# Attention layers of a fused four-layer kernel: the row parts made at the layer's start, a group's first weight half split ahead of the exponentials

## The chip, the cores and the metric

One Trainium2 chip; the kernel runs on 8 NeuronCores. Each core computes its own 128 of the 1,024 rows (two batches of 64) and nothing is exchanged between cores. The metric is the device time in microseconds (us) of the slowest core. Engines: PE (TensorE, matmuls), DVE (VectorE), ACT (ScalarE), POOL (GpSimd), SP (SyncE, which here issues the weight loads).

## What is computed

Eight blocks, each `x = x + block(layernorm(x))`, on x of 16 x 64 x 512 in fp32:

```python
x = x + _L0_xattn_ref(ctx, _layernorm(x), ctx)      # softmax over features, then a clustered linear layer
x = x + _L0_ffn_ref(_layernorm(x), ...)
x = x + _L1_xattn_ref(_layernorm(x), ctx, Wq, Wk, Wv, Wo, q_norm_w, k_norm_w)   # layer "a1"
x = x + _L1_ffn_ref(_layernorm(x), ...)             # ranked low-rank linear
x = x + _L2_xattn_ref(_layernorm(x), ctx, ctx, mask, Wq, Wk, Wv, Wo)            # layer "a2", rotary
x = x + _L2_ffn_ref(_layernorm(x), ...)             # gated feed-forward
x = x + _L3_xattn_ref(_layernorm(x), ctx, ctx)      # linear attention
x = x + _L3_ffn_ref(_layernorm(x), ...)             # 4-bit gated feed-forward
```

The change is in the two large attention layers. Both have 32 query heads and 8 key-value heads of 128 features, in 8 groups of 4 query heads. In L1 the keys are the 64 context rows and the 64 own rows of a batch (128 keys), and queries and keys are normalised to unit mean square; in L2 the keys are the 64 context rows, and queries and keys are rotated, the scores go through tanh and a mask. Softmax, values and the output projection follow, summed over the groups.

## The kernel before

`attention(m, rotary, n, layer, beside, keys)` builds both layers: `rotary=False` is a1, `rotary=True` is a2. A layer is a loop over the 8 groups g. The order of the steps is one list, `schedule`, written out by hand; every engine walks the same list (`run`) and has a function for the steps in which it takes part. So an entry's place in the list orders it on its own engine only, and semaphores join the engines. The steps of a group:

- `q_first`, `q` (PE): the query product, in two halves over k, each with its own 512 KB piece of weights.
- `kv` (PE, ACT, DVE): in a1 the product for keys and values, ACT squares (L935) and copies values (L936), DVE reduces the squares (L1041), runs a chain of small operations for 1/sqrt (L99 to L109) and scales queries (L1047) and keys (L1051). In a2 DVE rotates keys made earlier (L1033 to L1037).
- `use_q`: in a1 ACT squares the queries (L925); in a2 DVE multiplies by cos and sin (L1022 to L1024) and POOL adds the products (L894).
- `turn_q`, `turn_k` (PE transposes L1156, L1164; ACT copies L943, L949/L952).
- `scores` (PE L1175, then in a1 DVE maximum and its negative L1065, L1066, four ACT exponentials L966, DVE reciprocal L1068 and multiplication L885, shared with POOL's L885).
- `turn_p`, `heads`, `project` (PE L1186, L1203, L1212; ACT L980; DVE L1077).

From group 2 on (`NATIVE = 2`) a weight piece of the query product, and in a1 of the key-value product too, is used in two parts: ACT rounds it to fp32r (`Stream.high`, L197), DVE subtracts to get the rest (`Stream.low`, L203), and PE runs three faster products (L61, L62, L63) in place of one fp32 product. The steps are `high_first`/`low_first` for the first half of the query weights and `high_rest`/`low_rest` for the other pieces; at group g they work for group g + 2. Three buffers hold the parts, so ACT waits in `high` until PE has used the part three before. The rows need the same two parts: `xh` by ACT (L920 or L927, with `kvh` L929 in a1) and `xl` by DVE in `low_x` (L1086, with `kvl` L1089 in a1).

In a1 a group g of the loop is ordered: turn_q, turn_k, q_first(g+1), scores, q(g+1), use_q(g+1), high_first(g+2), low_first(g+2), kv(g+1), turn_p, high_rest(g+2), project(g-1), heads, low_rest(g+2). The weights come through eight buffers; SP loads piece n once piece n - 8 is used.

Of the kernel before, what the change touches and what calls it, by code (L numbers as in the profile page):

```python
# [21 lines left out]
ACT = mybir.ActivationFunctionType  # L22
# [9 lines left out]
BATCHES = P // C  # L32
# [721 lines left out]
def attention(m, rotary, n, layer, beside, keys=None):  # L754
# [44 lines left out]

    splits = lambda step, g: g < GROUPS and g >= NATIVE and step in (("q_first", "q") if rotary else ("q_first", "q", "kv"))  # L800
    queries = lambda g: [("q_first", g), ("q", g)]
    schedule = [("kv", 0), *queries(0), ("use_q", 0)] if rotary else [*queries(0), ("use_q", 0), ("kv", 0)]

    if rotary:
        schedule += [("q_first", 1), ("turn_q", 0), ("turn_k", 0), ("scores", 0), ("q", 1), ("use_q", 1), ("kv", 1), ("turn_p", 0),
                     ("high_first", 2), ("high_rest", 2), ("low_x", 0), ("low_first", 2), ("heads", 0), ("low_rest", 2)]
    else:
        schedule += [*queries(1), ("turn_q", 0), ("turn_k", 0), ("use_q", 1), ("scores", 0), ("high_first", 2), ("low_x", 0), ("low_first", 2),
                     ("kv", 1), ("turn_p", 0), ("high_rest", 2), ("heads", 0), ("low_rest", 2)]
    for g in range(1, G):  # L810
        schedule += [("turn_q", g), ("turn_k", g)]
        schedule += [("q_first", g + 1)] if g + 1 < G else []
        schedule += [("scores", g)]
        schedule += [("q", g + 1), ("use_q", g + 1)] if g + 1 < G else [("project", g - 1)]
        schedule += [("high_first", g + 2), ("low_first", g + 2)] if not rotary else []
        schedule += [("kv", g + 1)] if g + 1 < G else []

        schedule += [("keys_turn", 0)] if g + 1 == G else []
        schedule += [("project_first", g - 1)] if rotary and g + 1 < G else []
        schedule += [("turn_p", g)]  # L820
        schedule += [("high_first", g + 2), ("high_rest", g + 2), ("low_first", g + 2)] if rotary else [("high_rest", g + 2)]
        schedule += [("keys_exp", 0)] if g + 2 == G else []
        schedule += [("project_rest" if rotary else "project", g - 1)] if g + 1 < G else []
        schedule += [("heads", g), ("low_rest", g + 2)]
        schedule += [("keys", 0)] if g + 3 == G else []
# [79 lines left out]
    def scalar(act):  # L905
        if not rotary:
            act.wait_ge(m.s_xT, turned(layer))
            for b in range(BATCHES):
                act.activation(kvT[:, :, b, 1, :], m.xT[:, :, b * C:(b + 1) * C], ACT.Copy).then_inc(s_kvT, 1)

        def highs(steps, g):
            for step in steps:
# [3 lines left out]
        def use_q(g):  # L916
            if rotary:
                if g == 0:
                    act.wait_ge(m.s_xT, turned(layer))
                    act.activation(m.xh[:, :, :], m.xT[:, :, :], ACT.Copy).then_inc(m.s_xh, 1)  # L920
            else:
                act.wait_ge(s_q, base + g + 1)
                if g:
                    act.wait_ge(s_kn, base + g)
                act.activation(sq[:, 0:HG, :], q_ps[g][:, :].rearrange("p (h d) -> p h d", h=HG), ACT.Square).then_inc(s_sq, 1)  # L925
                if g == 0:
                    act.activation(m.xh[:, :, :], m.xT[:, :, :], ACT.Copy).then_inc(m.s_xh, 1)  # L927
                    act.wait_ge(s_kvT, 2 * BATCHES)
                    act.activation(kvh[:, :, :, :, :], kvT[:, :, :, :, :], ACT.Copy).then_inc(m.s_xh, 1)  # L929

        def kv(g):
            if not rotary:
# [68 lines left out]
    def vector(ve, order):  # L1001
# [9 lines left out]
        half = HD // 2  # L1011
        low, high = slice(0, half), slice(half, HD)

        def use_q(g):
            if rotary:

                src = q_ps[g][:, :].rearrange("p (h d) -> p h d", h=HG)
                wide = lambda table, c: table[:, c].unsqueeze(1).broadcast_to([P, HG, c.stop - c.start])
                ve.wait_ge(s_q, base + g + 1)
                if g:  # L1020
                    ve.wait_ge(s_qn, base + g)
                ve.tensor_tensor(qa[:, :, :], src, wide(cosq, slice(0, HD)), ALU.mult)  # L1022
                ve.tensor_tensor(qb[:, :, low], src[:, :, high], wide(sinq, low), ALU.mult)
                ve.tensor_tensor(qb[:, :, high], src[:, :, low], wide(sinq, high), ALU.mult).then_inc(s_rot, 1)  # L1024
# [29 lines left out]
        def scores(g):  # L1054
# [8 lines left out]
            else:  # L1063
                ve.wait_ge(s_s, base + g + 1)
                order.link(ve.tensor_reduce(mx[:, :], s_ps[:, :].rearrange("p (j k) -> p j k", j=4), AX.X, ALU.max))  # L1065
                ve.tensor_scalar(nb[:, :], mx[:, :], -1.0, None, ALU.mult).then_inc(s_nb, 1)  # L1066
                ve.wait_ge(s_e, base + g + 1)
            ve.reciprocal(rt[:, :], tot[:, :]).then_inc(s_rt, 1)  # L1068
            ve.wait_ge(s_rt, base + g + 1)
# [2 lines left out]
        def heads(g):  # L1072
# [2 lines left out]
                ve.wait_ge(s_wo, base + g)  # L1075
            src = o_ps[:, :].rearrange("p (b h r) -> p b h r", b=BATCHES, h=HG)
            ve.tensor_copy(o[:, :, :, :].rearrange("p h b r -> p b h r"), src).then_inc(s_oc, 1)  # L1077

        def lows(steps, g):
            for step in steps:  # L1080
                if splits(step, g):
                    m.stream.low(ve, *pieces(step, g))

        def low_x(_):
            ve.wait_ge(m.s_xh, 3 if rotary else 1)
# [892 lines left out]
```

## Time and profile before

| | |
|---|---|
| time, three runs | 396.17 (median), 422.52, 393.88 us |
| time of the profiled execution | 394.54 us |
| its span (slowest core, 6) and that of the others | 392.7 us; 385.5 to 390.3 us |
| PE busy / PE weight load | 339.1 us (86%) / 228.6 us (58%) |
| DVE / ACT / POOL busy | 237.3 (60%) / 148.0 (38%) / 69.6 (18%) us |
| chain that ended last | PE 62%, DVE 22%, ACT 9%, issue 4% |

The span runs from the first to the last instruction of the slowest core; the time of that execution is 1.84 us longer. Layer a1 runs from about 66 to 187 us of the span, a2 from about 199 to 290 us. A PE that is shown busy is not at its peak, since matmuls overlap. The chain is followed back from the last instruction, at each step to what released it.

### The profile page before, as it was taken

How to read it: one execution, taken by the hardware profiler on the slowest of the kernel's cores; microseconds unless marked ns; L12 is line 12 of the kernel's file. 1: busy time of each engine (PE TensorE's matmuls, PEld its weight loads, DVE VectorE, ACT ScalarE, POOL GpSimd, SP SyncE). 2: the span in 40 equal slices, each digit the busy share in tenths (PEclk: the TensorE clock that was granted, in tenths of full speed). 3: DMA queues.
4: the chain of work that ended last, by engine and by line, in shares of the span. 5: the costliest groups of instructions: out<-in, count | busy, mean ns of one | idle time of the engine just before them, and what ended most of it. 6: DMA issues, size and time to landing. Idle time of an engine off the chain costs nothing.

```text
span 392.7 us, 5445 instructions; the slowest of 8 cores (385.5 to 392.7 us)
## 1 busy us (share of the span) xinstructions
PE 339.1 (86%) x1835; PEld 228.6 (58%) x1835; DVE 237.3 (60%) x664; ACT 148.0 (38%) x378; POOL 69.6 (18%) x114
## 2 busy tenths in 40 slices
PE   0898779885999999988876999999889998699976
PEld 0697636574688667745433656665534544478754
DVE  5658644347777876653456677777240437377884
ACT  2545112252664466420114243333211110677761
POOL 2410000010111011100013111111000000177871
PEclk9999998986999999999998899999999998999997
DMA  7990236728599999995460987767447600000000
GB/s 205 233 309 13 59 111 181 216 101 228 118 291 263 246 257 300 285 243 171 163 211 15 274 284 227 222 218 223 146 111 212 220 0 0 2 2 2 4 0 28
DMA packets 20251, 62.77 MB, mean 160 GB/s; under 512 B 2858, under 2 KB 3754, under 8 KB 20216
## 3 DMA queue, kind: packets, MB, share of 16 engines
q1 hardware_dynamic: 18312, 56.84, 45.6%
q0 software_dynamic: 1904, 5.51, 9.1%
q8 instruction: 17, 0.28, 0.3%
q14 instruction: 18, 0.15, 0.2%
HBM read 67.58 MB, written 0.26 MB: 173 GB/s over the span
## 4 chain that ended last, share of the span: by engine, by line
PE 62%; DVE 22%; ACT 9%; issue 4%; POOL 1%; DMA 1%; DVEq 0%; ACTq 0%
PE bank L1212 10%; PE bank L55 7%; PE bank L1175 4%; PE bank L1793 4%; PE bank L1203 3%; PE bank L61 3%; PE bank L1807 3%; PE bank L843 3%; PE bank L63 3%; PE bank L62 3%; PE bank L1156 3%; PE bank L1440 2%; PE bank L675 2%; ACT sb_probs L966 2%; DVE sb_weights_low L203 2%
## 5 line engine op out<-in xcount | busy, mean ns | idle before, releaser
L1212 PE MATMUL bank<-sb_weights,sb_heads 128*128 128x512 f32 x128 | 58.7, 594 | 0.8 <-DVE sb_heads L1077 0.8
L885 POOL TENSOR_TENSOR sb_probs<-sb_probs,sb_a_rtotal 128x256 f32<-128x256 f32 (+1 forms) x16 | 10.8, 673 | 196.1 <-DVE sb_a_rtotal L1068 196.1
L203 DVE TENSOR_TENSOR sb_weights_low<-sb_weights,sb_weights_high 128x1024 fp32r<-128x1024 f32 x30 | 36.0, 1218 | 4.0 <-ACT sb_weights_high L197 4.0
L1212 PEld LDWEIGHTS bank<-sb_weights,sb_heads 128*128 128x128 f32 x128 | 23.1, 190 | 21.7 <-issue 20.1
L55 PE MATMUL bank<-sb_weights,sb_x_normed_turned 128*128 128x512 f32 (+1 forms) x80 | 33.5, 570 | 2.1 <-ACT sb_x_normed_turned L273 2.1
L197 ACT ACTIVATE sb_weights_high<-sb_weights 128x1024 fp32r<-128x1024 f32 x30 | 30.5, 1061 | 0.0
L943 ACT ACTIVATE sb_qT<-bank 128x512 f32<-128x512 f32 x16 | 9.6, 598 | 45.6 <-PE bank L1156 45.6
L1727 DVE SCALAR_TENSOR_TENSOR sb_f_gate_up<-bank,sb_f_scales,sb_f_gate_up 128x128 f32<-128x128 f32 x56 | 19.4, 346 | 10.8 <-ACT sb_f_gate_up L1672 9.1
L55 PEld LDWEIGHTS bank<-sb_weights,sb_x_normed_turned 128*128 128x128 f32 x80 | 14.8, 190 | 17.2 <-issue 12.9
L61 PE MATMUL bank<-sb_weights_high,sb_x_turned_high 128*128 128x512 f32 x48 | 22.0, 458 | 1.0 <-DVE sb_weights_low L203 1.0
L1175 PEld LDWEIGHTS bank<-sb_kT,sb_qT 128*128 128x128 f32 x128 | 18.0, 207 | 5.5 <-ACT sb_qT L943 4.3
L1793 PE MATMUL bank<-sb_f_x_part,sb_f_w 128*128 128x128 bf16 x336 | 21.1, 219 | 0.0
L1175 PE MATMUL bank<-sb_kT,sb_qT 128*128 128x128 f32 (+1 forms) x128 | 18.1, 288 | 3.4 <-ACT sb_qT L943 1.7
L1793 PEld LDWEIGHTS bank<-sb_f_x_part,sb_f_w 128*128 128x128 bf16 x336 | 19.2, 98 | 1.3 <-issue 0.7
L63 PE MATMUL bank<-sb_weights_high,sb_x_turned_low 128*128 128x512 f32 x48 | 19.9, 414 | 0.0
L62 PE MATMUL bank<-sb_weights_low,sb_x_turned_high 128*128 128x512 f32 x48 | 19.7, 411 | 0.0
L1156 PE MATMUL bank<-sb_ident,sb_q_rows 128*128 128x128 f32 x64 | 11.4, 305 | 9.6 <-DVE sb_q_rows L1047 8.2
L966 ACT ACTIVATE sb_probs<-bank,sb_a_nbias 128x128 f32<-128x128 f32 x32 | 11.3, 366 | 22.1 <-DVE sb_a_nbias L1066 22.1
L843 PE MATMUL bank<-sb_weights,sb_ctx_turned_own 128*128 128x256 f32 x64 | 16.2, 412 | 2.3 <-issue 2.3
L1750 DVE SCALAR_TENSOR_TENSOR sb_probs<-bank,sb_f_down_scales,sb_probs 128x128 f32<-128x128 f32 x52 | 16.8, 342 | 2.4 <-PE bank L1807 2.4
L1156 PEld LDWEIGHTS bank<-sb_ident,sb_q_rows 128*128 128x128 f32 x64 | 7.3, 150 | 16.6 <-DVE sb_q_rows L1047 11.8
L1635 POOL TENSOR_TENSOR sb_qT<-sb_qT 128x256 f32<-128x256 f32 x7 | 5.1, 726 | 65.1 <-ACT sb_qT L1681 65.1
(295 smaller groups left out, 713.4 us busy)
## 6 DMA issues: line engine op xcount, KB each, us to landing
sb_weights<-in_a_w SPq DMA_DIRECT2D x80, 512.0 KB, 5.7
sb_f_w<-in_f_w POOLq DMA_DIRECT2D x7, 768.0 KB, 10.4
sb_weights<-in_f_down SPq DMA_DIRECT2D x5, 512.0 KB, 4.7
sb_weights<-in_f_gate SPq DMA_DIRECT2D x4, 512.0 KB, 4.9
sb_weights<-in_f_up SPq DMA_DIRECT2D x4, 512.0 KB, 4.3
sb_weights<-in_c_w SPq DMA_DIRECT2D x2, 512.0 KB, 10.2
sb_weights<-in_r_w SPq DMA_DIRECT2D x2, 512.0 KB, 7.3
sb_l_x_twice<-in_x SPq DMA_DIRECT2D x3, 256.0 KB, 4.8
```

The source lines that it names most:

```text
L55: last = pe.matmul(ps, m.xT[:, k, :], w[:, i * width:(i + 1) * width], start=(k == 0), stop=(k == KT - 1))
L61: pe.matmul(ps, x[0], w[0], start=start, stop=False)
L62: pe.matmul(ps, x[0], w[1], start=False, stop=False)
L63: return pe.matmul(ps, x[1], w[0], start=False, stop=stop)
L197: act.activation(self.hi[k % HIGH][:, :], self.raw[n % RAW][:, :], ACT.Copy).then_inc(self.s_high, 1)
L203: ve.tensor_tensor(self.lo[k % HIGH][:, :], self.raw[n % RAW][:, :], self.hi[k % HIGH][:, :].bitcast(F32), ALU.subtract).then_inc(self.s_l ...
L843: last = pe.matmul(m.ps[bank][:, c], m.ctxT_own[:, k, :], w[:, k * KV:(k + 1) * KV], start=(k == 0), stop=(k == KT - 1))
L1156: last = pe.transpose(qT_ps[:, h * P:(h + 1) * P], qn[:, h, :], m.ident[:, :])
L1175: last = pe.matmul(s_ps[:, at * KEYS:(at + 1) * KEYS], qT[:, b, 2 * hp:2 * hp + 2, :].rearrange("p h r -> p (h r)"), kT[:, 0, b * C:(b + 1 ...
L1212: last = pe.matmul(y_ps[:, :], o[:, h, :, :].rearrange("p b r -> p (b r)"), w[:, c], start=(g == 0 and h == 0), stop=(g == G - 1 and h == ...
L1727: gate = ve.scalar_tensor_tensor(a, g_ps[u][:, g * P:(g + 1) * P], sgu[:, 0, t, g:g + 1], a, ALU.mult, ALU.add)
L1793: last = pe.matmul(ps[u][:, g * P:(g + 1) * P], w[:, t, c:c + P], xp[i][:, g, :], start=(i == 0), stop=(i == PARTS - 1))
```

## The change

The place of four kinds of steps in the order is changed; no operation is added or removed.

- `low_x` becomes the first step of a1, and in a2 the step behind `use_q` of group 0. Before it stood between the halves of group 2.
- In a1 ACT makes `xh` and `kvh` at the start of the layer, right behind the copies into `kvT`; before behind the squares of group 0's queries.
- In a1 `high_first(g+2)` moves from behind `use_q(g+1)` to the place between `q_first(g+1)` and `scores(g)`; for group 0 to the place right ahead of `scores(0)`. In a2 `high_first(2)` moves to the place right behind `scores(0)`, for that one group.
- In a1 `low_first(g+2)` is no step any more. DVE does it inside `scores(g)`, behind the negative maximum and ahead of the wait for the exponentials. The same goes for group 0.

```diff
-    schedule = [("kv", 0), *queries(0), ("use_q", 0)] if rotary else [*queries(0), ("use_q", 0), ("kv", 0)]
+    schedule = [("kv", 0), *queries(0), ("use_q", 0), ("low_x", 0)] if rotary else [("low_x", 0), *queries(0), ("use_q", 0), ("kv", 0)]
 
     if rotary:
-        schedule += [("q_first", 1), ("turn_q", 0), ("turn_k", 0), ("scores", 0), ("q", 1), ("use_q", 1), ("kv", 1), ("turn_p", 0),
-                     ("high_first", 2), ("high_rest", 2), ("low_x", 0), ("low_first", 2), ("heads", 0), ("low_rest", 2)]
+        schedule += [("q_first", 1), ("turn_q", 0), ("turn_k", 0), ("scores", 0), ("high_first", 2), ("q", 1), ("use_q", 1), ("kv", 1), ("turn_p", 0),
+                     ("high_rest", 2), ("low_first", 2), ("heads", 0), ("low_rest", 2)]
     else:
-        schedule += [*queries(1), ("turn_q", 0), ("turn_k", 0), ("use_q", 1), ("scores", 0), ("high_first", 2), ("low_x", 0), ("low_first", 2),
-                     ("kv", 1), ("turn_p", 0), ("high_rest", 2), ("heads", 0), ("low_rest", 2)]
+        schedule += [*queries(1), ("turn_q", 0), ("turn_k", 0), ("use_q", 1), ("high_first", 2), ("scores", 0), ("kv", 1), ("turn_p", 0),
+                     ("high_rest", 2), ("heads", 0), ("low_rest", 2)]
     for g in range(1, G):
         schedule += [("turn_q", g), ("turn_k", g)]
         schedule += [("q_first", g + 1)] if g + 1 < G else []
+        schedule += [("high_first", g + 2)] if not rotary else []
         schedule += [("scores", g)]
         schedule += [("q", g + 1), ("use_q", g + 1)] if g + 1 < G else [("project", g - 1)]
-        schedule += [("high_first", g + 2), ("low_first", g + 2)] if not rotary else []
         schedule += [("kv", g + 1)] if g + 1 < G else []
...
             for b in range(BATCHES):
                 act.activation(kvT[:, :, b, 1, :], m.xT[:, :, b * C:(b + 1) * C], ACT.Copy).then_inc(s_kvT, 1)
+            act.activation(m.xh[:, :, :], m.xT[:, :, :], ACT.Copy).then_inc(m.s_xh, 1)
+            act.wait_ge(s_kvT, 2 * BATCHES)
+            act.activation(kvh[:, :, :, :, :], kvT[:, :, :, :, :], ACT.Copy).then_inc(m.s_xh, 1)
...
-                if g == 0:
-                    act.activation(m.xh[:, :, :], m.xT[:, :, :], ACT.Copy).then_inc(m.s_xh, 1)
-                    act.wait_ge(s_kvT, 2 * BATCHES)
-                    act.activation(kvh[:, :, :, :, :], kvT[:, :, :, :, :], ACT.Copy).then_inc(m.s_xh, 1)
...
                 ve.tensor_scalar(nb[:, :], mx[:, :], -1.0, None, ALU.mult).then_inc(s_nb, 1)
+                lows(("q_first",), g + 2)
                 ve.wait_ge(s_e, base + g + 1)
```

`lows` is moved up in `vector` without a change. The order of the pieces in the stream of weights, and with it every load, stays as it was.

## Rows read from the trace of the kernel before

**Rows 1.** Chain of waits, a1, group 2: start us, us, what.
```profile
110.77 0.70 DVE sb_a_max L1065
...
111.76 0.24 ACT sb_probs L966
...
113.75 0.96 ACT sb_weights_high L197
114.73 1.23 DVE sb_weights_low L203
115.96 0.87 DVE sb_a_mean_square L1041
...
122.34 0.91 PE bank L1175 x8
...
123.37 0.70 DVE sb_a_max L1065
```

**Rows 2.** Timeline of that group: start, duration, engine, what; in brackets idle before, and releaser.
```profile
113.30 0.18 DVE L1068 RECIPROCAL sb_a_rtotal<-sb_a_total 128x4 f32<-128x4 f32 x1 [1.63 <-ACT sb_probs L966]
...
114.90 0.38 ACT L935 ACTIVATE sb_a_squares<-bank 128x256 f32<-128x256 f32 x1 [0.20 <-PE bank L63]
...
120.09 0.66 PE L1156 MATMUL bank<-sb_ident,sb_q_rows 128*128 128x128 f32 x4 [0.50 <-DVE sb_q_rows L1047]
```

**Rows 3.** Timeline of a1, group 6, which has no weights to split for group 8.
```profile
161.20 0.69 DVE L1065 TENSOR_REDUCE sb_a_max<-bank 128x4 f32<-128x512 f32 x1
...
165.31 0.38 ACT L935 ACTIVATE sb_a_squares<-bank 128x256 f32<-128x256 f32 x1 [1.12 <-PE bank L63]
...
165.72 0.95 DVE L1041 TENSOR_REDUCE sb_a_mean_square<-sb_a_squares 128x6 f32<-128x768 f32 x1 [1.36 <-ACT sb_a_squares L935]
...
169.95 0.66 PE L1156 MATMUL bank<-sb_ident,sb_q_rows 128*128 128x128 f32 x4
```

**Rows 4.** Timeline of a1, from its start to the transposes of group 1.
```profile
70.42 0.60 ACT L925 ACTIVATE sb_a_squares<-bank 128x512 f32<-128x512 f32 x1 [3.04 <-PE bank L55]
...
74.36 0.95 DVE L1041 TENSOR_REDUCE sb_a_mean_square<-sb_a_squares 128x6 f32<-128x768 f32 x1 [8.43 <-ACT sb_a_squares L935]
...
85.50 1.10 DVE L1086 TENSOR_TENSOR sb_x_turned_low<-sb_x_normed_turned,sb_x_turned_high 128x512 fp32r<-128x512 f32 x1
...
86.46 0.38 ACT L935 ACTIVATE sb_a_squares<-bank 128x256 f32<-128x256 f32 x1 [0.60 <-PE bank L1148]
...
88.79 0.94 DVE L1041 TENSOR_REDUCE sb_a_mean_square<-sb_a_squares 128x6 f32<-128x768 f32 x1
...
93.01 1.12 PE L1156 MATMUL bank<-sb_ident,sb_q_rows 128*128 128x128 f32 x4 [4.22 <-DVE sb_q_rows L1047]
```

**Rows 5.** Windows: us, busy and count of PE, PEld, DVE, ACT, POOL, clock, DMA share, GB/s.
```profile
93.00:98.00 5.00, 4.99 (x21) 4.42 (x22) 3.15 (x4) 0.96 (x2) 0.00 (x0) 0.60 0.66 205
```

**Rows 6.** Timeline of a2, group 0 to the split product of group 2.
```profile
203.92 0.42 DVE L1024 TENSOR_TENSOR sb_a_q_sin<-bank,sb_a_sin_q 128x256 f32<-128x256 f32 x1
204.41 1.26 POOL L894 TENSOR_TENSOR sb_q_rows<-sb_a_q_cos,sb_a_q_sin 128x512 f32<-128x512 f32 x1 [27.80 <-DVE sb_a_q_sin L1024]
...
212.11 1.98 DVE L1034 TENSOR_TENSOR sb_a_k_sin<-sb_a_keys_values,sb_a_sin 128x64 f32<-128x64 f32 x1
...
212.73 1.26 POOL L894 TENSOR_TENSOR sb_q_rows<-sb_a_q_cos,sb_a_q_sin 128x512 f32<-128x512 f32 x1
...
214.46 0.68 DVE L1086 TENSOR_TENSOR sb_x_turned_low<-sb_x_normed_turned,sb_x_turned_high 128x512 fp32r<-128x512 f32 x1
...
216.38 0.77 PE L61 MATMUL bank<-sb_weights_high,sb_x_turned_high 128*128 128x512 f32 x1 [1.00 <-DVE sb_weights_low L203]
```

**Rows 7.** Groups of POOL's instructions by line and shape: count, busy us, mean ns, idle before.
```profile
L885 POOL TENSOR_TENSOR sb_probs<-sb_probs,sb_a_rtotal 128x256 f32<-128x256 f32 x8 | 6.7, 842 | 143.7 <-DVE sb_a_rtotal L1068 143.7
...
L1635 POOL TENSOR_TENSOR sb_qT<-sb_qT 128x256 f32<-128x256 f32 x7 | 5.1, 726 | 65.1 <-ACT sb_qT L1681 65.1
```

**Rows 8.** Weight buffers, window 135.8 to 136 us: the load of `a1_wq7_0`, issued at 135.87.
```profile
DMA to landing us min/median/max: 8.1/8.1/8.1
```

More of the change, by code:

```diff
@@ L1012, in vector, with lows @@
         low, high = slice(0, half), slice(half, HD)
+        def lows(steps, g):
+            for step in steps:
+                if splits(step, g):
+                    m.stream.low(ve, *pieces(step, g))
         def use_q(g):
@@ L1077, in heads @@
             ve.tensor_copy(o[:, :, :, :].rearrange("p h b r -> p b h r"), src).then_inc(s_oc, 1)
[L1079 to L1082, printed above, removed]
         def low_x(_):
```

## The prediction

> **What bounds the kernel now.** I read the spans of the cores first: the slowest is core 6 with 392.7 us, and all numbers here are of that core. Then the chain of waits through a1. One turn of a group from maximum to maximum is 12.60 us (110.77 to 123.37) [rows 1], and groups 1 to 5 are alike. The reader is to see two engines hand over in the middle of it: behind the exponentials ACT copies the high half (L197, 0.96 us), DVE subtracts the low half (L203, 1.23 us), and only then reduces the squares for the next group's 1/sqrt (L1041). So work for group g+2 stands in front of work for group g+1, on the chain. The timeline shows holes that could take it: DVE sits idle 1.63 us for the exponentials, and PE sits idle 0.50 us ahead of the transposes, for DVE [rows 2]. PE is thus nearly full, and that caps what a shorter DVE chain can give. Last I read the first group of a1, where the chain runs through both low_x operations, and its counterpart in a2.
>
> **Groups 1 to 5 of a1.** Without the half in front, L1041 waits for the squares of keys (L935), which start at 114.90, once PE has ended the product [rows 2]. Group 6 shows how that runs, since it has no group 8 to split for: L1041 starts 0.41 us behind L935, and from maximum to transposes it takes 169.95 - 161.20 = 8.75 us, with no idle time left ahead of them on PE [rows 3]. With the half it is 120.09 - 110.77 = 9.32 us [rows 1, 2]. I take the difference, 0.57 us for each of five groups: **2.9 us**. It agrees with the 0.50 us that PE idles. Bounds a group: 0 (PE's ends are modelled, it may be full already) and 0.65 us (L1041 from 115.96 to 114.90 + 0.41 = 115.31) [rows 1, 2], so 0 to 3.3 us in all.
>
> What the moved halves cost in their new places. ACT's high half has to wait for a part buffer, which PE frees with the last matmul of q_first(g+1), that is where the scores start: 122.34. It ends 0.96 us later, at 123.3. The first exponential comes 111.76 - 110.77 = 0.99 us behind the maximum's start, so at 123.37 + 0.99 = 124.36 [rows 1]; about 1.0 us is to spare and I cost it at nothing. If that cover went, each us of lateness beyond it would stand ahead of the exponentials. DVE's low half then takes 1.23 us of its 1.63 us idle time, which leaves 0.40 us [rows 1, 2]: nothing. DVE reads only SBUF there and POOL has no work. Queued behind ACT's new wait are only the exponentials; behind DVE's new wait for the high half stands the reciprocal, for which PE's turn_p and POOL's multiplication wait.
>
> The weights: the load of a1_wq7_0 is issued at 135.9 and lands 8.1 us later, at 144.0 [rows 8]. The new copy would want it at about 147.6, where that group's scores start (122.34 + 2 x 12.60) [rows 1]. Spare 3.6 us. If no load moved forward at all while the groups up to there gain 4 x 0.57 = 2.3 us, 1.3 us would be left. So no stall. SP's queue sees no new issue, only its waits end earlier; POOL's queue has the same loads in the same places.
>
> **Group 0 of a1.** L1086, L1089 and L203 go from between the probabilities and L1041. low_x runs at the layer's start, where DVE idles 8.43 us up to 74.36, and its ACT part ahead of the first query squares, where ACT idles 3.04 us up to 70.42 [rows 4]; low_first hides behind the exponentials as above. L1041 then waits for L935, which starts at 86.46; with the 0.41 us of group 6 it starts at 86.87 instead of 88.79 [rows 3, 4]: **1.9 us**. Bounds: 1.9, and 88.79 - 85.50 = 3.3 where the product of keys ends early enough for L1041 to follow the probabilities at once.
>
> **TensorE's clock.** In the idle time of 4.22 us ahead of the transposes [rows 4] the granted clock falls to half (1.2 GHz), and the work from 93 to 98 us has 0.60 of it [rows 5]. That loses 5.0 x 0.40 = 2.0 us. After the change the idle time is 4.22 - 1.92 = 2.3 us. It may be short enough to keep 2.4 GHz, or the clock falls as before and comes back as late after the work begins. Bounds -0.3 and 2.0 us; I take **0.5 us**, near the lower, as the half-used stretch ahead of the idle time stays.
>
> **a2.** Of the 1.00 us that PE idles ahead of L61, low_x is 0.60 us: DVE ran L1086 (214.46) ahead of L203 [rows 6]. With low_x gone from there L61 starts 0.60 us earlier. The high half on ACT was not what DVE waited for. In its new place low_x follows L1024 on DVE at about 204.25 us, beside POOL's L894, which starts at 204.41 and on which the transposes wait. Both read two operands in SBUF. The trace shows that such a pair does not run side by side: L1034, a 128x64 operation, takes 1.98 us, up to 214.09, and POOL's second L894 runs up to 213.99 [rows 6]. Here DVE is first, so POOL is the one to wait. Its L885 (128x256) beside DVE's takes 842 ns, against 726 ns for an operation of that size with DVE not in its way [rows 7]: 0.12 us, for a DVE operation of 0.43 us. L1086 has 0.52 us left when L894 begins. Bounds of the delay: 0 and 0.68; by proportion 0.15, and since more of L1086 is left I take 0.3 us. Net **0.3 us**, bounds -0.1 and 0.6.
>
> The Trainium skill (SBUF — State Buffer, Who interferes with whom) gives a stricter rule: the first of the two holds a shared port pair for its whole instruction and the other blocks fully. By it L894 would wait to the end of L1086, 0.52 us, and a2 would give 0.1 us. L1034 agrees with it; L885 at +0.12 us is less than it says.
>
> **Sum.** 2.9 + 1.9 + 0.5 + 0.3 = 5.6 us; span 392.7 - 5.6 = 387.1; with the 1.84 us outside it 388.9 us, against the profiled execution's 394.54. The median of the runs, 396.17, is 1.6 us above that, the lowest 0.7 us below it. The forecast is **389.0 us**.
>
> **Rivals.**
> 1. *The clock stays up in group 1 of a1.* For it: the idle time nearly halves. Against it: the clock fell with PE mostly waiting already. 5.6 - 0.5 + 2.0 = 7.1 us: 387.4. Chance 0.14.
> 2. *PE is the bound in the loop already.* For it: PE is idle only 0.50 of 12.60 us. Against: group 6. Then 2.9 us go: 391.8. Chance 0.12.
> 3. *The loads bind.* For it: a load takes 8.1 us to land. If transfers slow as they are asked for faster and let only half of the loop's gain through, 2.9 / 2 = 1.5 us goes: 390.4. Chance 0.08.
> 4. *POOL is shut out for all of low_x in a2*: L894 starts 0.52 us later, 0.2 us more than taken: 389.1. For it: L1034. Against it: L885. Chance 0.14. It is the rule of the Trainium skill's page SBUF — State Buffer.
> 5. *Slower: the high half comes late and holds up the exponentials.* Place: ACT between turn_k and L966. Up to 1.0 us late costs nothing; from 1.0 + 0.57 us late on, each group is slower than before. At 3 us late: (2.0 - 0.57) x 5 = 7 us, less the 2.7 us of the rest: 399. Against it: 3.6 us to spare at the load, and a buffer freed 2.0 us ahead of the exponentials. Chance 0.05.
> 6. *The reorder does nothing for the chain* (DVE waits for the high half as it did): only group 0's part comes, or not even that: 392 to 394.5. Chance 0.05.
>
> **Numbers.** The forecast's own case has 0.42, with 387.5 to 390.6. The range 386.4 to 392.6 holds it and rivals 1 to 4; rivals 5 and 6 and the edges are left out. 2% is about what a measurement can tell from no change; that line lies at 386.7 by the profiled execution and at 388.2 by the median. Half of rival 1 and the edge of the forecast's case reach it: faster 0.20. Slower is rival 5 alone: 0.04. Within 2%: 0.76.
>
> **What would show it.** In the changed trace: a turn of groups 1 to 5 of a1 of about 12.03 us, L1041 behind L935 by 0.4 us and no idle time ahead of L1156; L203 between L1066 and L1068 with the reciprocal not later; L197 ending ahead of the first L966; in group 0 an idle time of PE of about 2.3 us; in a2 L894's start or length grown by 0.3 us, and L61 released 0.3 us earlier in all. The prediction is wrong if the turn stays at 12.6 us, if L966 waits for L197, or if the gain shows up as idle time at the loads.

## The result, and the profile after

The change came out 0.56% faster: the ratio of the changed kernel's time to that of the kernel before, over 37 runs of each on one chip, is 0.9944, with a 95% interval of 0.9925 to 0.9963. That is 2.2 us, certain in sign, and within the 2% that a short measurement calls no change. The medians of all runs are 392.42 and 397.25 us. (Runs disturbed by a lower clock on half the chip are left out of every ratio here.) The forecast, 389.0 us, stood for 1.4% faster. So the direction was right and the size was more than twice what was measured. The question is where the rest went.

The profiled execution of the changed kernel took 389.87 us, 2.4 us below the median of its like. Its slowest core is core 6 again, with 388.1 us; the others have 384.1 to 387.1.

The loop of a1 on that core, in the timeline (start, duration, engine, line, what; in brackets the idle time before and its releaser):

```profile
105.05 1.06 ACT L197 ACTIVATE sb_weights_high<-sb_weights 128x1024 fp32r<-128x1024 f32 x1 [0.70 <-PE bank L63]
105.97 0.69 DVE L1069 TENSOR_REDUCE sb_a_max<-bank 128x4 f32<-128x512 f32 x1
...
106.78 1.22 DVE L203 TENSOR_TENSOR sb_weights_low<-sb_weights,sb_weights_high 128x1024 fp32r<-128x1024 f32 x1
106.97 0.37 ACT L965 ACTIVATE sb_probs<-bank,sb_a_nbias 128x128 f32<-128x128 f32 x1 [0.86 <-DVE sb_a_nbias L1070]
...
108.50 0.18 DVE L1073 RECIPROCAL sb_a_rtotal<-sb_a_total 128x4 f32<-128x4 f32 x1 [0.51 <-ACT sb_probs L965]
...
110.52 0.95 DVE L1045 TENSOR_REDUCE sb_a_mean_square<-sb_a_squares 128x6 f32<-128x768 f32 x1 [1.38 <-ACT sb_a_squares L934]
...
114.75 0.65 PE L1156 MATMUL bank<-sb_ident,sb_q_rows 128*128 128x128 f32 x4
...
118.04 0.69 DVE L1069 TENSOR_REDUCE sb_a_max<-bank 128x4 f32<-128x512 f32 x1
```

Lines have moved by four to five: L1069 is the maximum that was L1065, L1045 the sum of squares that was L1041, L1073 the reciprocal. This part of the plan happened as written. The high half (L197) ends 0.86 us ahead of the first exponential (forecast 1.0), the low half (L203) sits in DVE's idle time, of which 0.51 us is left [rows 2 had 1.63], and L1045 no longer follows a subtraction. From maximum to transposes it is 114.75 - 105.97 = 8.78 us (forecast 8.75, [rows 3]), PE has no idle time ahead of them, and a turn takes 118.04 - 105.97 = 12.07 us against 12.60 [rows 1].

The first two groups of the same core, in the same view, answer to [rows 4]:

```profile
67.46 0.69 DVE L1086 TENSOR_TENSOR sb_x_turned_low<-sb_x_normed_turned,sb_x_turned_high 128x512 fp32r<-128x512 f32 x1 [1.74 <-ACT sb_x_turned_high L910]
...
77.97 0.66 PE L1156 MATMUL bank<-sb_ident,sb_q_rows 128*128 128x128 f32 x4 [1.24 <-DVE sb_q_rows L1051]
...
84.81 0.95 DVE L1045 TENSOR_REDUCE sb_a_mean_square<-sb_a_squares 128x6 f32<-128x768 f32 x1 [0.77 <-ACT sb_a_squares L934]
...
89.03 1.00 PE L1156 MATMUL bank<-sb_ident,sb_q_rows 128*128 128x128 f32 x4 [1.94 <-DVE sb_q_rows L1051]
```

From transposes to transposes the first turn takes 89.03 - 77.97 = 11.06 us; on seven cores it is 11.06 to 11.07 (core 3, whose clock fell early, 12.67), against 13.49 to 13.50 on the six cores of before where the clock stayed up. That is 2.43 us, inside the bounds of 1.9 to 3.3.

So on these cores a1 gave what it should. The next table cuts every core's span at the four copies of the turned x (L273), which begin the two attention layers, the small layer r1 between them and the last stage, which is all that comes behind a2. Means of the 8 cores, in us; one execution of each kernel is profiled, and all stage times below come from such single executions:

| stage | before | after | difference |
|---|---|---|---|
| up to a1 | 64.67 | 65.07 | +0.40 |
| a1 | 122.10 | 117.02 | -5.08 |
| r1 | 9.97 | 9.97 | 0 |
| a2 | 91.96 | 92.73 | +0.77 |
| behind a2 | 100.54 | 101.38 | +0.84 |
| mean span | 389.25 | 386.17 | -3.08 |

Three things took from the gain. In a1, 1.0 us of the mean: cores 1, 2, 5 and 6 took 116.0 us, 6.1 less than before, cores 0, 3, 4 and 7 took 117.0, 118.9, 119.6 and 116.7. In a2, 0.8 us, though an edit there was meant to save 0.3. And behind a2, 0.8 us, in code that the change doesn't touch, on seven cores alike: 101.43 to 101.61 us, where seven cores of before had 100.26 to 100.45.

### The profile page after: what moved, and what is told of

Read it like the earlier page. It is cut to its first block, busy times and chain, and to the rows that moved or that the text cites. A ratio compares the mean times of both kernels' runs of the same rounds, so it can differ in the third digit from the quotient of the medians.

```text
span 388.1 us, 5445 instructions; the slowest of 8 cores (384.1 to 388.1 us)
## 1 busy us (share of the span) xinstructions
PE 338.1 (87%) x1835; PEld 226.9 (58%) x1835; DVE 236.4 (61%) x664; ACT 148.7 (38%) x378; POOL 70.2 (18%) x114
## 4 chain that ended last, share of the span: by engine, by line
PE 75%; DVE 13%; ACT 5%; issue 4%; POOL 2%; DMA 1%; DVEq 0%; ACTq 0%
PE bank L1212 15%; PE bank L55 8%; PE bank L61 5%; PE bank L62 5%; PE bank L63 5%; PE bank L1175 4%; PE bank L1203 4%; PE bank L1793 4%; PE bank L843 3%; PE bank L1807 3%; PE bank L1156 3%; PE bank L1440 3%; PE bank L675 2%; PE bank L1779 2%; PE bank L1148 2%
## 5 line engine op out<-in xcount | busy, mean ns | idle before, releaser
L1212 PE MATMUL bank<-sb_weights,sb_heads 128*128 128x512 f32 x128 | 59.8, 603 | 0.8 <-DVE sb_heads L1082 0.8
L55 PE MATMUL bank<-sb_weights,sb_x_normed_turned 128*128 128x512 f32 (+1 forms) x80 | 35.2, 592 | 2.1 <-ACT sb_x_normed_turned L273 2.1
L203 DVE TENSOR_TENSOR sb_weights_low<-sb_weights,sb_weights_high 128x1024 fp32r<-128x1024 f32 x30 | 36.0, 1217 | 0.0
L197 ACT ACTIVATE sb_weights_high<-sb_weights 128x1024 fp32r<-128x1024 f32 x30 | 30.5, 1056 | 4.8 <-PE bank L63 4.8
L61 PE MATMUL bank<-sb_weights_high,sb_x_turned_high 128*128 128x512 f32 x48 | 22.4, 466 | 0.8 <-issue 0.8
L843 PE MATMUL bank<-sb_weights,sb_ctx_turned_own 128*128 128x256 f32 x64 | 17.6, 437 | 1.9 <-issue 1.9
L843 PEld LDWEIGHTS bank<-sb_weights,sb_ctx_turned_own 128*128 128x128 f32 x64 | 14.2, 226 | 5.5 <-issue 3.2
L894 POOL TENSOR_TENSOR sb_q_rows<-sb_a_q_cos,sb_a_q_sin 128x512 f32<-128x512 f32 x8 | 10.6, 1319 | 34.8 <-DVE sb_a_q_sin L1028 34.8
L1082 DVE COPY sb_heads<-bank 128x512 f32<-128x512 f32 x16 | 10.9, 684 | 9.3 <-PE bank L1203 9.3
```

Of the source, the lines that this page charges most:

```text
L55: last = pe.matmul(ps, m.xT[:, k, :], w[:, i * width:(i + 1) * width], start=(k == 0), stop=(k == KT - 1))
L61: pe.matmul(ps, x[0], w[0], start=start, stop=False)
L197: act.activation(self.hi[k % HIGH][:, :], self.raw[n % RAW][:, :], ACT.Copy).then_inc(self.s_high, 1)
L203: ve.tensor_tensor(self.lo[k % HIGH][:, :], self.raw[n % RAW][:, :], self.hi[k % HIGH][:, :].bitcast(F32), ALU.subtract).then_inc(self.s_l ...
L843: last = pe.matmul(m.ps[bank][:, c], m.ctxT_own[:, k, :], w[:, k * KV:(k + 1) * KV], start=(k == 0), stop=(k == KT - 1))
L1212: last = pe.matmul(y_ps[:, :], o[:, h, :, :].rearrange("p b r -> p (b r)"), w[:, c], start=(g == 0 and h == 0), stop=(g == G - 1 and h == ...
```

## The experiments

**Each layer's part alone.** Does a2 lose by its own edit, or by what a1's does to it?

```
a1_only: the new order in a1, the old schedule in a2
a2_only: the old order in a1, the new schedule in a2
```

> The change in a1 alone; a2 is as in the kernel before. In the profile of the changed kernel a1 took 117.0 us in the mean of the cores against 122.1 before, the whole span only 3.1 us less. Theory A (a1's gain is real and is given back further on by TensorE's clock, which falls at other places of the program once the program ahead of them is shorter): a1 again near 117, but a2 and the stage behind a2 differ from before's 92.0 and 100.3 us although none of their instructions is changed; mean span 385.5 to 387.5. Theory B (a2's own edit gives the gain back, by POOL and VectorE getting in each other's way): a2 92.0 and the rest 100.3 as before, mean span 384.

> The change in a2 alone; a1 is as before. Theory A: L894 of group 0 is 0.3 us longer, L61 of group 2 comes 0.3 us earlier in all, a2 within 0.4 us of 92.0 and the rest 100.3; ratio 1.000. Theory B: a2 0.8 us or more above before's 92.0, as in the changed kernel's mean of 92.7.

Measured: a1_only 0.9949 [0.9868, 1.0031] and a2_only 0.9954 [0.9881, 1.0027]. Neither ratio tells much; the stages do. With a1's part alone a1 takes 116.0 to 116.1 us on cores 1, 2 and 4 (116.4 to 120.3 on the others), but a2, with its schedule as before, takes 94.38 us on average against 91.96, and the last stage 101.83 against 100.54. The mean span is 389.5 us, above theory A's 385.5 to 387.5 and no less than before's 389.25: in this execution the gain was given back whole. With a2's part alone a2 takes 91.78 and the last stage 100.30. So a2's own edit saves 0.2 us, and what a2 and the last stage lose comes from a1's part. Windows of core 2 show by what (us, busy time and count of PE, PE's weight load, DVE, ACT, POOL, granted clock, DMA share, GB/s). The kernel before, in a2:

```profile
207.00:212.00 5.00, 3.52 (x10) 1.20 (x9) 4.05 (x9) 2.67 (x5) 2.98 (x4) 1.00 0.01 3
212.00:217.00 5.00, 3.41 (x10) 2.66 (x11) 4.51 (x7) 1.15 (x3) 0.53 (x1) 0.50 0.57 91
217.00:222.00 5.00, 5.00 (x20) 3.60 (x19) 1.64 (x5) 0.80 (x2) 0.51 (x1) 0.82 0.96 270
```

The changed kernel, whose a2 starts 5.1 us earlier on this core (192.07 against 197.13):

```profile
202.00:207.00 5.00, 4.53 (x11) 1.73 (x10) 2.85 (x9) 2.85 (x5) 2.38 (x4) 0.66 0.00 0
207.00:212.00 5.00, 3.65 (x13) 2.56 (x13) 4.54 (x7) 0.98 (x3) 1.16 (x1) 0.73 0.64 96
212.00:217.00 5.00, 5.00 (x23) 3.53 (x23) 2.14 (x6) 0.80 (x2) 0.50 (x1) 0.93 1.00 329
```

On core 1 of the changed kernel:

```profile
207.00:212.00 5.00, 4.32 (x15) 3.51 (x14) 2.60 (x3) 0.77 (x2) 0.00 (x0) 0.50 0.92 168
212.00:217.00 5.00, 5.00 (x12) 3.31 (x12) 3.15 (x9) 0.80 (x2) 0.90 (x2) 0.52 1.04 408
```

With a1's part alone, core 2:

```profile
207.00:212.00 5.00, 3.43 (x11) 2.65 (x12) 4.05 (x7) 0.77 (x2) 0.06 (x1) 0.66 0.77 115
212.00:217.00 5.00, 5.00 (x18) 3.98 (x18) 1.89 (x6) 0.80 (x2) 0.51 (x1) 0.65 1.00 374
```

The reader is to see where the 0.5 (1.2 GHz) falls. Before, it lies on 212 to 217, where PE is busy 3.41 of 5 us. On core 2 of the changed kernel 202 to 207 is hit, where PE is busy 4.53 of 5, yet a2 is not longer there (91.69 us, before 92.05). The loss is on cores 1, 5 and 6: on core 1 the stretch reaches through 212 to 217, where PE has no idle time at all, and with a1's part alone it reaches into it. The work and the order of PE's instructions are the same; only where the falls lie on them has moved. In a2 the clock was low for 6.8 us on each core of before; in the changed kernel for 3.4 (core 0), 6.8 (cores 2, 3, 4, 7) and 13.6 us (cores 1, 5, 6), and a2 takes 90.74, 91.5 to 92.0 and 94.7 to 95.0 us in that order. The low stretch of before was not free either: without it a2 takes 90.23 us (before_small_fill, below), 1.7 less.

Where the main low stretch begins behind a2's start goes with the loss. On the 8 cores of before it is 14.4 to 14.9 us behind it, and in a1_only 16.9 to 17.1 on seven cores, which take 94.7 to 94.9 us; the clock is also low for longer there, 10.2 to 13.6 us in all against 6.8. On core 6 of a1_only it is 14.3 with 6.8 us in all, and a2 takes 91.77. The time since the start of the span doesn't decide it: core 0 of a1_only begins a2 at 195.2 us and takes 94.86, core 3 of before begins it at 195.5 and takes 91.85. What one such stretch costs is plainest in r1, which takes 9.97 us on every core of both kernels and 11.66 on core 3 of a1_only, whose clock is at half from 185.9 to 189.3 us:

```profile
186.00:191.00 5.00, 5.00 (x11) 2.43 (x11) 2.63 (x16) 0.39 (x2) 0.00 (x0) 0.67 0.08 33
```

**The last stage moved by hand.** If a shift alone is enough, the kernel before should lose there too when its last stage is shifted.

```diff
+        keep_running(m, pe, 1, 2)     # two dummy matmuls at the start of the last stage's first product
```

> The kernel before, with two matmuls more that nobody reads (0.86 us) at the start of the gated feed-forward layer, behind a2. Theory A (where the clock falls in the last layer depends on when the program gets there): the clock falls some 9 us ahead of the end, as it does on seven cores of the changed kernel and on one of before, and the stage behind a2 takes 100.3 + 0.86 + 1.2 = 102.4 us. Rival (the changed kernel's last layer is slower for another reason, as the order of its loads): 101.2 us.

Measured: 1.0577, all seven times between 416 and 425 us. In the profiled one six cores had a granted clock of 0.81 from about 100 to 260 us, and three of these 0.50 for 20 us more in the last stage; what brought that on is open. Only cores 2 and 3 can be read: 103.31 and 103.28 us behind a2, against 100.3. The dummies were not what I took them for. In the timeline four records stand for the two of them:

```profile
289.59 1.98 PE L259 MATMUL bank<-sb_ctx_turned_own,sb_ident 128*128 128x512 f32 x4 [0.69 <-ACT sb_x_normed_turned L273]
```

Their 1.98 us on the timeline hold a little overlap with what follows; each dummy takes 0.86 us, twice what I had planned with. Two add 1.7, and 100.3 + 1.7 = 102.0, as cores 0 and 4 show, whose clock had recovered by then (101.99 and 101.98); the other 1.3 us is one fall of the clock, at 338 to 341 us (core 2; 341 to 344 on core 3). It comes with a shift, but in another place than the changed kernel's (375 to 383), so this run is in line with the idea and doesn't settle it.

**PE kept busy in the idle stretches.** If the clock takes the gain, dummy work in idle time must bring it back, and the reorder must then show its full worth.

```diff
+        def fill(bank, n): keep_running(m, pe, bank, n)   # ahead of: turn_q 0 and 1, heads 0 (both layers),
+                                                          # scores 0 and turn_p 0 (a2), and the late down products
```

> The changed kernel with TensorE kept at work in its idle times: matmuls that nobody reads (0.43 us each) ahead of the transposes of groups 0 and 1 and of heads of group 0 in a1, at six waits of groups 0 and 1 of a2, and four of them in the 1.9 us idle time ahead of the last layer's third-last down product. If TensorE's clock is what takes a1's gain back, the clock stays at full from a1's start to the end on nearly every core, a1 takes 114.5 to 115.5 us (116.0 in the changed kernel's undisturbed cores), a2 88 to 89 (91.8 in the median), the stage behind a2 100.2 (101.5); mean span about 379 to 381, time 2% or more under before. Rival: the dummy matmuls delay the real ones and the clock falls all the same; mean span 386 or more.

> The kernel before with the same matmuls (eight in place of four in its longer idle time ahead of group 1's transposes in a1). With the clock up in both, the difference to the filled changed kernel is the worth of the reorder by itself. If the terms of the sum were right but for the clock: 2.4 + 5 x 0.57 in a1 and 0.2 in a2, so a mean span 5.5 us above the filled changed kernel, and still 3 us or so under before. If the reorder by itself gives less, the difference is smaller.

Measured: the filled changed kernel 0.9859 [0.9763, 0.9955], the filled kernel before 0.9957 [0.9925, 0.9989]. At twice their planned length the dummies overfilled: the last stage took 101.8 in both, 1.5 us more than 100.3, for no fall of the clock. The layers tell more: a1 116.1 against 122.3, a2 90.9 against 91.5 us. The mean spans, 385.3 and 390.9 us, are 5.6 apart, where the unfilled kernels are 3.1 apart, though 385.3 misses the 379 to 381 that was expected; the medians, 391.39 and 395.53, are 4.1 apart. I then halved each dummy, to 256 columns (0.43 us); the filled changed kernel also has a2's low_x ahead of the query products (x_early, below):

```diff
+        pe.matmul(m.ps[bank][:, 0:256], m.ident[:, :], m.ctxT_own[:, 0:2, :]...)   # x 2, 1, 4 in a1; 2, 1, 2, 1, 1 in a2; 4 at the end
```

> The changed kernel with a2's low halves of x ahead of its query products, and with dummy matmuls of 0.43 us in TensorE's idle stretches (a1: 2 ahead of the query transposes of group 0, 1 ahead of its heads, 4 ahead of the transposes of group 1; a2: 2, 1, 2, 1, 1 at the same kind of place; 4 ahead of the down products of the last f3 tiles). They compute nothing. The profile is read by stages between the three turns of x. Theory A (the reorder is worth what was predicted in a1, and the clock falling later, in stages of unchanged order, takes most of it back): no fall of the clock in a1, a2 or ahead of the last 2 us; a1 116.0 on cores whose weights are not late, a2 90.5, the last stage 100.3, mean span of the cores 383 (384 where two or three cores wait for weights), the time 387 to 388, 0.980 of before. Rival (clock periods are free and fall as often whatever TensorE does in these stretches): a2 92.7, last stage 101.4, time 391 to 392, 0.99. Rival (the loads of f_w in a1 are the main loss): a1 117 or more on most cores.

> The kernel before with the same small dummy matmuls (8 instead of 4 ahead of the transposes of group 1 in a1, and 3 ahead of those of group 0 in a2, where its idle stretches are longer). It is the partner of the filled changed kernel: the difference of the two is the reorder at a clock that doesn't fall. Theory A: a1 121.3 (122.1 without its one slow stretch), a2 91.1, last stage 100.3, mean span 387.5, time 391.5, 0.988 of before; so the reorder alone is worth 5.3 in a1 and 0.6 in a2, against 2.2 measured between the unfilled kernels. Rival (the reorder is worth only what the unfilled kernels show): mean span 385 to 386, within 2.5 us of the filled changed kernel.

When these were run, cores 4 to 7 of both kernels had a granted clock of 0.81 for some 15 us at a time in places common to them (about 72 to 91 and 296 to 316 us), so cores 0 to 3 are compared, and neither kernel has a ratio of its own (medians 391.06 and 397.47 us). Where no late load and no fall to half struck, a1 takes 114.6 us in the changed kernel (cores 1, 2, 3) and 119.8 to 120.0 in the one before; a2 89.62 against 90.23; the last stage 100.26 to 100.32 against 100.9 to 101.1 (0.81 from 301.5 us on). **Without the falls to half the reorder is worth 5.3 us in a1 and 0.6 in a2**, 5.9 together. Some 0.4 of it is the early low_x, which the change doesn't have; the other 5.5 us are to be held against 5.1, the sum without its term for the clock. (The mean spans, 384.10 and 389.15 us, hold what cores 4 to 7 lost and late loads too.) Both a1 are 1.4 us shorter than I expected (116.0 and 121.3): the clock had cost either more than I had allowed. That a cost of equal size stood in both is why the difference came out as forecast.

**The end alone.** Seven of eight cores of the changed kernel lose the clock from between 375 and 379 us on, one core of before did, from 384. The idle stretch of PE just before it, ahead of L1807, is 1.9 us long in both. So the stretch alone doesn't cause the fall. Nor does the stretch at a given time of the span: cores 3 and 6 of the changed kernel begin the last stage at 286.54 and 286.57 us, and core 3 keeps its clock there while core 6 loses it at 379.3.

```diff
+            if t == QT - 3:
+                pe.wait_ge(s_corrc, QT)
+                # 4 x 0.43 us of dummy matmuls, nothing else is changed
```

> The changed kernel with 4 dummy matmuls of 0.43 us in the one idle stretch of TensorE of the last stage (1.89 us ahead of the down products of the third tile from the end), and nothing else. Theory (that stretch ends TensorE's full clock some 2 us behind it on 7 of 8 cores, where it did so on one of 8 before): the last stage takes 100.3 instead of 101.5 on most cores, the clock doesn't fall before the last 2 us, mean span 385.0, time 391.2, 0.991 of before. Rival (the fall there comes from elsewhere, from where the periods happen to lie): last stage stays at 101.4 to 101.5, and the time at 392.4.

Measured: 0.9896 [0.9835, 0.9956], last stage 100.25, 100.26 and 100.30 us on cores 0, 2 and 3, and no core had a fall between 370 and 382 us. (Core 1 lost 0.6 us by a fall at 321 us, and cores 4 to 7 took 103 to 104 us with a clock of 0.81 from about 297 to 312.) Core 2 in windows, first the changed kernel, then the filled one:

```profile
374.00:379.00 5.00, 3.77 (x36) 2.78 (x37) 3.46 (x13) 1.19 (x5) 2.65 (x7) 0.76 0.01 3
379.00:384.00 5.00, 3.03 (x17) 1.83 (x14) 1.81 (x5) 0.00 (x0) 0.00 (x0) 0.84 0.07 28
```

```profile
374.00:379.00 5.00, 4.88 (x46) 3.36 (x43) 4.05 (x15) 1.97 (x8) 3.59 (x8) 1.00 0.01 3
379.00:384.00 5.00, 3.14 (x23) 1.93 (x22) 2.75 (x9) 0.27 (x1) 0.10 (x1) 1.00 0.01 2
```

That shows the cause for the last stage: fill the idle time and the 1.2 us is back. The forecast for the whole, a mean span of 385.0 and 391.2 us, was missed with 387.5 and a median of 394.36; the latter is no measure against 392.42, since on this chip the kernel before took 399.8.

**The loads.** The last 1.0 us is in a1. Core 4 of the changed kernel, group 4, in the timeline:

```profile
128.22 0.69 DVE L1069 TENSOR_REDUCE sb_a_max<-bank 128x4 f32<-128x512 f32 x1
130.63 1.06 ACT L197 ACTIVATE sb_weights_high<-sb_weights 128x1024 fp32r<-128x1024 f32 x1 [4.04 <-DMA sb_weights<-in_a_w]
131.60 0.35 ACT L965 ACTIVATE sb_probs<-bank,sb_a_nbias 128x128 f32<-128x128 f32 x1
131.72 1.23 DVE L203 TENSOR_TENSOR sb_weights_low<-sb_weights,sb_weights_high 128x1024 fp32r<-128x1024 f32 x1 [2.61 <-ACT sb_weights_high L197]
```

The high half waits 4.04 us for a load, and the exponentials stand behind it: the mechanism of rival 5. This turn takes 15.85 us, and then the clock falls as well, from 135.0 to 138.4. Cores 0 and 7 wait 3.0 and 2.7 us at the same piece, `a1_wq6_0` (the first half of group 6's query weights), and lose 1.0 and 0.8 us. It is issued at 116.0 and lands at 130.6, 14.6 us later (before: 121.1 to 128.9, 7.8 us). The DMA issues of core 4 between 95 and 135 us (engine, count, KB each, median us to landing), before and after:

```profile
sb_weights<-in_a_w SPq DMA_DIRECT2D x15, 512.0 KB, 7.6
sb_f_w<-in_f_w POOLq DMA_DIRECT2D x3, 768.0 KB, 9.5
```

```profile
sb_weights<-in_a_w SPq DMA_DIRECT2D x15, 512.0 KB, 10.9
sb_f_w<-in_f_w POOLq DMA_DIRECT2D x4, 768.0 KB, 11.6
```

Four loads of the last stage's weights now fall into the same 40 us, not three, and the DMA engines were full before (a share of 0.98 to 1.04, below). In a1_only, with the same a1, five of eight cores have a wait of 2.3 to 4.5 us for such a piece. Three kernels take them away:

```diff
fw_late:       all seven sb_f_w loads beside groups 1 to 7 of a2, none in a1
fw_split:      three beside groups 0 to 2 of a1, four in a row behind a2's first L894
small_fill_fw: small_fill with the two of groups 3 and 4 of a1 moved beside groups 4 and 6 of a2
```

> The changed kernel, with the seven loads of the last layer's weights (sb_f_w, 768 KB each, POOL's queue) issued in a2's groups 1 to 7 in place of a1's groups 0 to 6. In the changed kernel three of eight cores stand still in a1's group 4 for the load of the half that is now wanted earlier (1.0, 0.8 and 3.8 us). If the loads' rate is what makes it late, no L197 waits for a DMA here, groups 2 to 7 of a1 take 60.25 us on every core (60.2 to 64.0 in the changed kernel), and the mean span falls by 0.6 us; a2's turns stay at 9.4 us. If it is the place in the order alone, the waits stay.

> The changed kernel; of the seven loads of the last layer's weights three stay in a1's groups 0 to 2 and four go to a2, behind the first sum of the rotated queries, where the trace shows the DMA engines idle. If the rate of the loads makes the half late in a1's group 4, and a2's later groups were what suffered with all seven loads there (turns of 10 us in place of 9.4), then here no L197 waits for a DMA, groups 2 to 7 of a1 take 60.25 us on all cores, and groups 2 to 7 of a2 stay at 46.96 us. Rival: the four loads in a row hold up POOL or the weights of a2's groups 2 and 3; a2 is longer by 1 us or more.

> The filled changed kernel with two of the seven 768 KB loads of f3's weights moved, those beside groups 3 and 4 of a1, to beside groups 4 and 6 of a2. Theory (two or three of eight cores wait for a1_wq6_0, up to 4 us, because POOL's loads and the weight pieces now share a shorter loop): a1's groups 2 to 6 take 60.3 on all 8 cores, a2 rises by 0 to 0.6 and no more, mean span 0.4 to 0.9 below the filled kernel, time 386 to 387, 0.978. Rival (any load of f3's moved into a2 holds a2's own weights, as all seven did by 2.8 us and four in a row by 8 us): a2 rises by over 1 and the time is no lower than the filled kernel's.

Measured: fw_late 0.9975 [0.9913, 1.0036]; fw_split 1.0114 [1.0041, 1.0186]; small_fill_fw 0.9801 [0.9674, 0.9927]. In all three, the five turns from group 2 to group 7 of a1 take 60.2 to 60.3 us on every core, where the changed kernel had 61.0, 61.1 and 64.0 on the three. So the waits come from these loads. Where they went decides the rest. With all seven in a2 the weights of a2 are late instead; core 2 of fw_late, line L197 between 200 and 260 us:

```profile
  DMA sb_weights<-in_a_w: 5.2, 5
```

a2 takes 95.95 us, and four loads in a row make it 101.9. Two, placed apart, cost it nothing: a2's turns 2 to 7 take 46.95 us as without them. Its mean span, 382.87 us, is 1.2 below small_fill's (384.10) and the lowest of all profiled; by its ratio it is 2.0% below the kernel before on its chip, with an interval too wide to say by how much. The changed kernel alone wasn't run on that chip; small_fill's median there, 391.06 us, is no different from the 390.89 of this one.

**POOL beside low_x.** In the changed kernel, core 2, a2's first L894:

```profile
197.73 0.68 DVE L1086 TENSOR_TENSOR sb_x_turned_low<-sb_x_normed_turned,sb_x_turned_high 128x512 fp32r<-128x512 f32 x1
197.89 1.64 POOL L894 TENSOR_TENSOR sb_q_rows<-sb_a_q_cos,sb_a_q_sin 128x512 f32<-128x512 f32 x1 [27.80 <-DVE sb_a_q_sin L1028]
...
199.59 0.66 PE L1156 MATMUL bank<-sb_ident,sb_q_rows 128*128 128x128 f32 x4 [1.45 <-POOL sb_q_rows L894]
```

```diff
-    schedule = [("kv", 0), *queries(0), ("use_q", 0), ("low_x", 0)] if rotary else ...
+    schedule = [("kv", 0), ("low_x", 0), *queries(0), ("use_q", 0)] if rotary else ...
```

> The changed kernel with a2's low_x ahead of the query products' results in VectorE's list, in place of behind them. If low_x makes POOL's first L894 longer (1.64 us against 1.26), L894 is 1.26 us again and the transposes of group 0 start 0.38 us sooner after a2's rows are ready (5.09 in place of 5.47 us from the copy of xT to the first transpose's part behind it). If POOL's longer time has another cause, it stays.

With L1086 out of its way, on core 2 of x_early:

```profile
195.78 1.26 POOL L894 TENSOR_TENSOR sb_q_rows<-sb_a_q_cos,sb_a_q_sin 128x512 f32<-128x512 f32 x1 [27.79 <-DVE sb_a_q_sin L1028]
197.09 0.42 PEld L1156 LDWEIGHTS bank<-sb_ident,sb_q_rows 128*128 128x128 f32 x4 [1.90 <-POOL sb_q_rows L894]
197.09 0.66 PE L1156 MATMUL bank<-sb_ident,sb_q_rows 128*128 128x128 f32 x4 [1.07 <-POOL sb_q_rows L894]
```

L894 is 0.38 us shorter and so is PE's idle time. In the single run of it the time was 394.37 us, mean span 386.08, no different from the changed kernel's 386.17: the 0.38 us is real and drowns in where the clock falls.

## Why the prediction was wrong

**Groups 1 to 5** (2.9 us): right. Turns of 12.60 to 12.63 us became 12.02 to 12.07 on cores that don't wait for weights, 0.57 each. Rival 2 (PE as the bound) falls.

**Group 0** (1.9 us): the step was right, at 2.43 us its size was not. L1045 does start as forecast, 0.41 to 0.42 us behind the squares of keys (now L934). But I took the start of the squares, 86.46, from core 6, whose clock was low from 80.0 to 83.4 and stretched the product of keys ahead of them. On core 2 of the kernel before, without that fall, they started at 84.09 and L1041 at 86.96:

```profile
84.09 0.39 ACT L935 ACTIVATE sb_a_squares<-bank 128x256 f32<-128x256 f32 x1
...
86.96 0.94 DVE L1041 TENSOR_REDUCE sb_a_mean_square<-sb_a_squares 128x6 f32<-128x768 f32 x1
```

That is 86.96 - 84.09 - 0.41 = 2.46 us to be had, which seven cores then got (2.43). Core 6 got 3.4, its own fall included (14.42 to 11.06).

**The clock in a1** (0.5 us): right in size. The second turn went from 14.5 to 14.9 us on the eight cores to 13.3 to 13.7 on seven, in the mean by 1.1, of which 0.57 is the loop's. The clock still falls, for 3.4 us instead of 6.8, and no longer in the middle of the wait but just behind it: on core 6 the wait of 1.94 us (forecast 2.3) ends at 89.03, and the clock is low from 89.2 to 92.6. Rival 1, that it stays up, falls.

**The loads** ("So no stall", rival 3 at 1.5 us with 0.08): the first step that failed. I took one load of one core, `a1_wq7_0` at 8.1 us, and gave it the same 8.1 after the change. The piece that binds is `a1_wq6_0`, and its 7.8 us became 14.6. Three of eight cores paid, 3.8, 1.0 and 0.8 us, 0.7 us of the mean; rival 5 had the mechanism, with a chance of 0.05, and was right in all but its size. (The other 0.3 us that a1 lost is core 3's, whose clock fell in group 0.) The numbers were there to see: on core 4 of before the DMA share is 0.98 to 1.04 in every 6 us from 104 to 134. Here the same loads, asked for in less time, landed later.

**a2** (0.3 us): the edit gave 0.2 in a2_only, since L894 took 0.38 us longer where I took 0.3. (The 0.60 us ahead of L61 came: in the small-filled pair the second turn of a2 goes from 11.18 to 10.59 us.) The Trainium skill (SBUF — State Buffer, Who interferes with whom) has POOL wait to the end of DVE's operation. L1086 had 197.73 + 0.68 - 197.89 = 0.52 us left, and L894 grew by 0.38: between my 0.3 and the rule's 0.52 of rival 4, which the trace doesn't bear out in full. But the stage got 0.8 us slower, not faster. Here the sum had no term at all.

**What the sum left out** is the main failure. It ended with the last edited line, and took every stage behind it as a constant. A2 lost 1.0 us against its own part (0.8 measured, -0.2 by the edit) and the last stage 0.8 (1.2 on seven cores), since with a1's part in, TensorE's low stretches lie on other work: in a2 on more of it than before, and in the last stage from 375 us on, where there was none on seven cores. Against the sum of 5.6 us: a1 gave 6.1 on undisturbed cores (5.3 forecast), less 1.0 for waits and falls in a1, less 0.8 in a2, less 0.8 at the end, less 0.4 ahead of a1 (which no edit touches and which scatters from 61.7 to 67.4 us by core): 3.1 us in the mean of the profiled cores. The many runs, whose mean core span is 386.67 us, say 2.2 for the time. That the clock is what takes the gain is shown by the filled pairs, 5.6 us between the mean spans and 5.9 by stages, and by the end filled alone. That a1's part is what moves the falls is shown by a1_only and a2_only, one execution each. How it moves them stays open: no instruction there differs and no wait is new, the time since the span's start is not what decides, and before_shift, which was to show that a shift does it, lost its clock in another place.

**The metric.** I made the sum on core 6 of before, the only one with a fall at the end (102.19 us behind a2), as if its losses were the kernel's. Seven cores stood at 100.3. After, seven have that loss, and one, core 3, has not.

## What to carry to other kernels

Cost a reorder in the stage it edits, and then ask of each later stage of the slowest engine whether its clock was low while it *worked* or while it *waited*: a low stretch over waits costs less than one over full work, and a change further ahead can move it from the one to the other. Where the DMA share is near 1 in the loop that you shorten, find the load with the least time to spare on every core, and don't carry its landing time over. And take the gain by stage and by core, since one time of the slowest core mixes four effects of about 1 us each.

## What the runs showed of the hardware

A low stretch of the granted clock of 3.4 us that falls on full work costs up to 1.7 us: r1 took 11.66 us with one on core 3 of a1_only, 9.97 without. And core 6 of the changed kernel, with one at 270 to 273 us, took 94.96 us for a2, 2.99 more than core 3; its first two turns explain 1.25 of it (22.13 against 20.88), and 1.7 is left for that stretch. One that lies in part on waits costs less: the 6.8 us of before in a2 cost 1.7 us (91.96 against 90.23 without). The same code of a2, behind the old a1 and the new one, took 91.96 and 94.38 us in the mean, and the only difference that the traces show is where and for how long the clock was low. The eight cores of the one profiled execution, with the same program, took 90.7 to 95.0 us for a2. The Trainium skill (TensorE: Matmul & The Clock Gate, What's actually happening) says that what watches TensorE's activity runs free of the kernel's start; that scatter agrees with it.

A 128x512 matmul in fp32 with a 128x128 weight is two records, and 16 records in a row take 7.03 us (before_fill), 0.44 us each; two such matmuls made the last stage of before_shift 1.7 us longer, 0.86 each. And 768 KB loads of another queue delay the 512 KB weight pieces by a lot. From 95 to 135 us, on cores 0, 2 and 4, a piece lands in a median of 5.3, 5.8 and 6.7 us with none of them (fw_late), 7.9, 10.0 and 7.6 with three (before), and 10.6, 8.2 and 10.9 with four (after).
